# Linear attention on a Trainium2 chip: value and normaliser in one product, tokens on partitions, and a new order around FFN1

**Trace summary.** The page is one execution under the profiler, slowest core; times in us unless marked ns, Lnnn a source line. Parts: engine busy times, 40 slices in busy tenths (PEclk is TensorE's granted clock), DMA queues, the critical chain, the costliest instruction groups (busy, mean ns, idle before and its releaser), DMA issues.

```text
span 2382.2 us, 33928 instructions; the slowest of 8 cores (2373.3 to 2382.2 us)
## 1 busy us (share of the span) xinstructions
PE 2296.7 (96%) x11044; PEld 1048.0 (44%) x11044; DVE 1582.4 (66%) x2043; ACT 1223.5 (51%) x1569; POOL 123.2 (5%) x166
## 2 busy tenths in 40 slices
PE   5999999989998999999999999999999999999997
PEld 2444444434444444444444444444444444444443
DVE  5678987867677677777658888888884333235544
ACT  4647777766656555555556766666663000011222
POOL 1000000000000000000001110110110000000000
PEclk8999999999999999999999999999999999999999
DMA  8899899878864466676546666666665533366764
GB/s 260 261 267 260 254 261 264 257 237 268 286 208 148 174 239 241 235 251 225 191 150 223 217 235 214 235 235 212 234 206 198 184 133 133 121 218 236 265 238 168
DMA packets 95546, 526.53 MB, mean 221 GB/s; under 512 B 10576, under 2 KB 10704, under 8 KB 59536
## 3 DMA queue, kind: packets, MB, share of 16 engines
q1 hardware_dynamic: 71728, 405.60, 52.0%
q0 software_dynamic: 23648, 118.76, 14.5%
HBM read 439.12 MB, written 85.20 MB: 220 GB/s over the span
## 4 chain that ended last, share of the span: by engine, by line
PE 72%; DVE 8%; issue 7%; ACT 6%; DMA 5%; DVEq 0%; ACTq 0%; POOLq 0%; SPq 0%
PE psa L795 24%; PE psa L902 16%; PE psb L795 9%; PE psa L649 8%; PE psb L902 6%; PE psa L734 4%; DMA arena<-w2s 3%; PE psb L734 2%; DVE arena L1251 2%; DMA arena<-x 1%; ACT arena L1094 1%; PE psa L631 1%; DVE arena L1423 1%; DVE arena L1356 1%; DMA arena<-wv 1%
## 5 line engine op out<-in xcount | busy, mean ns | idle before, releaser
L795 PE MATMUL psa<-arena 128*128 128x512 f16 x3520 | 791.4, 380 | 21.7 <-ACT arena L1112 11.7
L795 PEld LDWEIGHTS psa<-arena 128*128 128x128 f16 x3520 | 341.3, 98 | 449.4 <-issue 50.9
L902 PE MATMUL psa<-arena 128*128 128x512 fp8e4 x1760 | 385.2, 379 | 0.7 <-ACT arena L1219 0.7
L795 PE MATMUL psb<-arena 128*128 128x512 f16 x1408 | 325.7, 379 | 0.0
L649 PE MATMUL psa<-arena 128*128 128x512 bf16 x1280 | 309.4, 379 | 2.1 <-DVE arena L1298 2.1
L902 PEld LDWEIGHTS psa<-arena 128*128 128x128 f16 x1760 | 172.2, 98 | 208.6 <-issue 1.3
L795 PEld LDWEIGHTS psb<-arena 128*128 128x128 f16 x1408 | 137.7, 98 | 165.7 <-issue 0.2
L649 PEld LDWEIGHTS psa<-arena 128*128 128x128 bf16 x1280 | 122.1, 98 | 140.4 <-issue 6.0
L1086 ACT ACTIVATE arena<-arena 128x2048 f16<-128x2048 f32 x86 | 171.8, 1998 | 1.0 <-DMA arena<-w1s 1.0
L1094 ACT ACTIVATE arena<-arena 128x2048 f16<-128x2048 f32 x86 | 171.7, 1996 | 0.0
L1125 ACT ACTIVATE arena<-arena 128x512 f32<-128x512 f32 x88 | 55.0, 625 | 213.6 <-DVE arena L1488 213.1
(11 more groups left out here) (145 smaller groups left out, 2512.3 us busy)
## 6 DMA issues: line engine op xcount, KB each, us to landing
arena<-w3s SPq DMA_DIRECT2D x88, 1024.0 KB, 6.0
arena<-w1s SPq DMA_DIRECT2D x90, 512.0 KB, 7.5
arena<-w2s SPq DMA_DIRECT2D x90, 512.0 KB, 6.2
arena<-w1s SPq DMA_DIRECT2D x43, 1024.0 KB, 6.7
arena<-w2s SPq DMA_DIRECT2D x43, 1024.0 KB, 6.4
arena<-hids SPq DMA_DIRECT2D x13, 2816.0 KB, 12.0
arena<-x POOLq DMA_DIRECT2D x32, 1024.0 KB, 8.8
hids<-arena POOLq DMA_DIRECT2D x44, 512.0 KB, 7.6
```

Source lines behind the costliest of these rows:

```text
L795: mm = pe.matmul(bank(dst), w[:, 128 * d:128 * d + 128], x(d), start=(first and d == 0), stop=(d == 7), skip_group_check=True)
L902: mm = pe.matmul(bank(dst), w, cb[sl][:, k], start=(first and k == 0), stop=(k == KP - 1), skip_group_check=True)
```

**Starting point.**

| | before |
|---|---|
| median of 3 runs | 2387.95 us |
| the profiled execution | 2383.75 us |
| its span, slowest core | 2382.2 us |
| spans of the 8 cores | 2373.3 to 2382.2 us |
| granted clock of TensorE, mean per core | 0.992 to 0.994 |
| PE, DVE, ACT busy | 96%, 66%, 51% of the span |
| share of PE in the chain that ended last | 72% |
| DMA | 526.53 MB, mean 221 GB/s |

**Computes.**

```python
# per core: x is [2048, 2048]; 16 query heads, 4 key/value heads, head size 128
xn = layernorm(x)
q, k, v = heads(xn @ Wq.T), heads(xn @ Wk.T), heads(xn @ Wv.T)
qf = elu(rope(q)) + 1                  # kf the same; each key head serves 4 query heads
def step(state, z, q_s, k_s, v_s):     # one token after the other
    state += outer(k_s, v_s)           # 128 x 128
    z += k_s
    return (q_s @ state) / (q_s @ z + 1e-6)
x = x + layernorm(attention @ Wo.T)
# FFN; tern(w) = clip(round(w / (mean|w| + 1e-8)), -1, 1)
h = sigmoid(xn2 @ tern(w1).T) * (xn2 @ tern(w2).T)       # 2048 -> 5632, xn2 = layernorm(x)
x = x + layernorm(h @ tern(w3).T)                        # 5632 -> 2048
```

**Patch.** Numerators and denominators come from the same products. Each block of values has a column of ones behind each key head (129 columns, filled by GpSimd at the start), the state is 128x129, and scores and queries are now the weights of the product while values and state move through: for each of the 4 query heads one product of 129 columns with the scores and one with the queries, with tokens on the partitions of the output. DVE adds the epsilon to 4 columns, takes 4 reciprocals a token and multiplies into an SBUF tile; TensorE turns that back with four 128x128 transposes at the end of the unit, and ACT copies the result to the queries' place, after its pieces of that unit. The step's products stand after 5 instead of 4 products of the unit. Some `gam` pieces go from DVE to ACT; their number, order and units stay. Around FFN1, the signs of the first weights get two buffers, two of their sums on DVE move one block later, the second sign of a strip goes ahead of the gates on ACT, and the sums of unit 3 go ahead of two of its additions on DVE.

```diff
@@ -114,7 +114,7 @@
                 gamma(("u", r), "A")
-            elif r >= LAG and r % 4 == 0:
+            elif r >= LAG and r % 2 == 0:
                 gamma(("u", r), "AA")
@@ -266,6 +266,12 @@
 
+        def heads(c0, n):
+            return psb[:, 0:684].rearrange("p (h c) -> p h c", c=171)[:, :, c0:c0 + n]
+
+        def turned():
+            return psb[:, 768:1024].bitcast(BF16)
+
         def bankh(k):
@@ -277,7 +283,8 @@
         kf_all = b16(KF, 4 * S).rearrange("p (g t) -> p g t", t=S)
-        v_all = b16(VT, NT * 512).rearrange("p (i o) -> p i o", o=512)
+        v_one = [b16(VT + 1032 * i if i < 15 else TMP + 3072, 516).rearrange("p (g o) -> p g o", o=129)
+                 for i in range(NT)]
         ring = [f32((RING if n < 4 else Q0 + 16384) + 4096 * n, 1024) for n in range(8)]
@@ -288,7 +295,7 @@
         sm = [b16(TMP + 8192 + 1024 * n, 512) for n in range(2)]
-        rc = f32(TMP + 10240, 512)
+        o_t = [b16(TMP + 10240 + 1024 * n, 512) for n in range(2)]
         cst_t = b16(FIX, 512)
@@ -304,6 +311,7 @@
         gsum = col[:, 16:19]
+        den, rden = col[:, 32:36], col[:, 36:40]
         thr = col[:, 20:26]
@@ -558,6 +567,8 @@
         def _(pool):
+            pool.memset(b16(VT, 15 * 516), 1.0)
+            pool.memset(b16(TMP + 3072, 516), 1.0).then_inc(v_set, 1)
             for i in range(NT):
@@ -670,10 +681,8 @@
                 kt = ktok[(j // 4) % 2][:, 128 * (i % 4):128 * (i % 4) + 128]
-                pe.matmul(bank(6, 0, 128), kt, v_all[:, i, 128 * g:128 * g + 128],
-                          start=(i == 0), stop=False, skip_group_check=True)
-                pe.matmul(bank(6, 128, 128), kt, ones,
-                          start=False, stop=False, skip_group_check=True).then_inc(t_sc, 1)
+                pe.matmul(bank(6, 0, 129), kt, v_one[i][:, g], start=(i == 0), stop=False,
+                          skip_group_check=True).then_inc(t_sc, 1)
 
@@ -681,16 +690,21 @@
                     pe.wait_ge(t_st, upd_count(j - 1))
-                pe.matmul(bank(4), v_all[:, i, 128 * g:128 * g + 128], sm[j % 2],
-                          start=True, stop=(i == 0))
-                if i > 0:
-                    pe.matmul(bank(4), st[(j - 1) % 2][:, 0:128], qchunk(g, i), start=False, stop=True)
-                after(pe, t_x, j)
-                mm = pe.matmul(bank(5), ones, sm[j % 2], start=True, stop=(i == 0))
-                if i > 0:
-                    mm = pe.matmul(bank(5), st[(j - 1) % 2][:, 128:256], qchunk(g, i),
-                                   start=False, stop=True)
+                for h in range(4):
+                    out = psb[:, 171 * h:171 * h + 129]
+                    mm = pe.matmul(out, sm[j % 2][:, 128 * h:128 * h + 128], v_one[i][:, g],
+                                   start=True, stop=(i == 0), skip_group_check=True)
+                    if i > 0:
+                        mm = pe.matmul(out, qchunk(g, i)[:, h], st[(j - 1) % 2][:, 0:129],
+                                       start=False, stop=True, skip_group_check=True)
                 mm.then_inc(t_nd, 1)
+
+            def turn(j):
+                pe.wait_ge(t_dv, j + 1)
+                for h in range(4):
+                    mm = pe.transpose(turned()[:, 128 * h:128 * h + 128],
+                                      o_t[j % 2][:, 128 * h:128 * h + 128], ident)
+                mm.then_inc(t_tr, 1)
 
@@ -713,10 +727,10 @@
                 j = r - LAG
-                unit_mms(r, 0, 4)
+                unit_mms(r, 0, 5)
                 if j >= 1:
                     num_den(j - 1)
-                unit_mms(r, 4, 8)
+                unit_mms(r, 5, 8)
                 if j >= 0:
@@ -727,6 +741,8 @@
                     rot(r - 1)
+                if j >= 1:
+                    turn(j - 1)
                 unit_mms(r, 14, 16).then_inc(a_p, 1)
@@ -987,7 +1004,9 @@
                 act.wait_ge(a_pv, i + 1)
-                act.copy(v_all[:, i], bank(i % 2)).then_inc(a_v, 1)
+                if i == 0:
+                    act.wait_ge(v_set, 1)
+                act.copy(v_one[i][:, :, 0:128], hv(bank(i % 2))).then_inc(a_v, 1)
 
@@ -1014,19 +1033,17 @@
 
-            def recip(j):
-                act.wait_ge(t_nd, j + 1)
-                after(act, t_o, j)
-                act.activation(rc, bank(5), AF.Ln, bias=eps_at).then_inc(t_ln, 1)
-                act.wait_ge(t_ln, j + 1)
-                act.activation(rc, rc, AF.Exp, scale=-1.0).then_inc(t_x, 1)
+            def evict_o(j):
+                act.wait_ge(t_tr, j + 1)
+                act.copy(qchunk(j // 16, j % 16), hv(turned())).then_inc(t_o, 1)
 
...
                     exp_r(r - 2)
+                place = ("u", r) if r < NU else ("t", r - NU)
+                use_pieces(place)
                 if r - LAG >= 1:
-                    recip(r - LAG - 1)
-                use_pieces(("u", r) if r < NU else ("t", r - NU))
+                    evict_o(r - LAG - 1)
 
@@ -1067,12 +1084,11 @@
                     act.wait_ge(g_thr, 1)
-                    act.wait_ge(t_x, 64)
                     act.wait_ge(t_o, 64)
...
                 act.activation(aw(0, n), land0[n % 2], AF.Sign, bias=thr[:, 2 * w:2 * w + 1])
-                after(act, p0_q, n)
-                act.activation(sgn2[:, 0:1024], land0[n % 2], AF.Sign,
+                after(act, p0_q, n - 1)
+                act.activation(sgn2[:, 1024 * (n % 2):1024 * (n % 2) + 1024], land0[n % 2], AF.Sign,
                                bias=thr[:, 2 * w + 1:2 * w + 2]).then_inc(p0_sgn, 1)
@@ -1185,10 +1201,10 @@
                     below3(2 * W3_AT[hc] + 1)
+                if u >= 4 and hc + 1 < NHC and q == 0:
+                    sign_b(nxt + 1)
                 gate2(u)
                 gate1(u)
-                if u >= 4 and hc + 1 < NHC and q == 0:
-                    sign_b(nxt + 1)
                 if u >= 3 and hc + 2 < NHC and q == 1:
@@ -1308,11 +1324,21 @@
                 after(dve, t_nd, j)
-                dve.tensor_copy(st[j % 2], bank(6, 0, 256)).then_inc(t_st, 1)
+                dve.tensor_copy(st[j % 2][:, 0:129], bank(6, 0, 129)).then_inc(t_st, 1)
+
+            def den_eps(j):
+                dve.wait_ge(t_nd, j + 1)
+                dve.tensor_scalar(den, heads(128, 1), EPS_ATT, None, OP.add).then_inc(t_dn, 1)
+
+            def den_recip(j):
+                dve.wait_ge(t_dn, j + 1)
+                dve.reciprocal(rden, den).then_inc(t_rc, 1)
 
             def attn_out(j):
-                dve.wait_ge(t_x, j + 1)
-                dve.tensor_tensor(qchunk(j // 16, j % 16), hv(bank(4)), hv(rc), OP.mult).then_inc(t_o, 1)
+                dve.wait_ge(t_rc, j + 1)
+                after(dve, t_tr, j - 1)
+                dve.tensor_tensor(hv(o_t[j % 2]), heads(0, 128), rden[:, :, None].to_broadcast([128, 4, 128]),
+                                  OP.mult).then_inc(t_dv, 1)
 
@@ -1323,9 +1349,14 @@
                     cos_sin(r - 1)
+                if j >= 1:
+                    den_eps(j - 1)
                 if 2 <= r <= NU + 1:
...
                     elu1(r - 2)
+                if j >= 1:
+                    den_recip(j - 1)
+                    attn_out(j - 1)
                 if 0 <= j < 64:
@@ -1334,8 +1365,6 @@
                     k_tokens(15)
-                if j >= 1:
-                    attn_out(j - 1)
                 use_pieces(("u", r) if r < NU else ("t", r - NU))
@@ -1415,7 +1444,7 @@
                 dve.wait_ge(p0_sgn, n + 1)
-                dve.tensor_tensor(aw(0, n), aw(0, n), sgn2[:, 0:1024], OP.add).then_inc(p0_q, 1)
+                dve.tensor_tensor(aw(0, n), aw(0, n), sgn2[:, 1024 * (n % 2):1024 * (n % 2) + 1024], OP.add).then_inc(p0_q, 1)
 
@@ -1454,6 +1483,9 @@
                 x1_tile(i - 1)
+                if i == 15:
+                    tern0(2)
+                    tern0(3)
                 stat_o(i, 0)
@@ -1469,9 +1501,9 @@
                     diffs0(i - 2)
-                if i in (13, 14):
-                    tern0(2 * (i - 13))
-                    tern0(2 * (i - 13) + 1)
+                if i == 13:
+                    tern0(0)
+                    tern0(1)
             sums(0, (0,))
@@ -1584,14 +1616,14 @@
                 c12(u)
+                if u == 3:
+                    tern(5)
+                    sums(2)
                 c11(u)
...
                     gam3(k)
-                if u == 3:
-                    tern(5)
-                    sums(2)
                 if hc in W3_AT and q == 1:
```

More of the change, by code:

```diff
@@ L368, in build_nc @@
         a_exp, a_min, a_fin = sem("a_exp"), sem("a_min"), sem("a_fin")
-        t_s, t_m, t_nd, t_ln, t_x = sem("t_s"), sem("t_m"), sem("t_nd"), sem("t_ln"), sem("t_x")
+        t_s, t_m, t_nd, t_dn, t_rc = sem("t_s"), sem("t_m"), sem("t_nd"), sem("t_dn"), sem("t_rc")
+        t_dv, t_tr, v_set = sem("t_dv"), sem("t_tr"), sem("v_ones")
         t_o, t_sc, t_st = sem("t_o"), sem("t_sc"), sem("t_st")
@@ L781, in _ @@
                         if i == 2:
```

(2 more changed lines are left out.)

**Outcome.** The kernel needs nearly the same time, 0.33% more.

The kernel after takes 2396.67 us (median of 5 runs, 2391.11 to 2399.4) against 2387.95 us: a ratio of 1.0033 [1.0019, 1.0046], some 8 us slower. The prediction was 2369 us, between 2354 and 2385. All ratios here leave disturbed runs out, while a median can hold some.

The account below looks back on a forecast made before the run. TensorE was taken as the bound in the attention units, though not a full one. Products 13 us + waits 7 - late pieces 5 + FFN1 entrance 4 = 19 us faster: 2369 us, 8 times in 10 between 2354 and 2385.

Parts of the forecast that it names:

- Attention's products: Attention steps: TensorE's own work falls from 0.98 to 0.77 us, 13 us in 64 steps, all on the path.
- Half of the 15.3 us of TensorE's waits: Attention: of TensorE's waits before the numerators (10.8 us) and the rotation (4.5 us), 7 us come back despite new short waits.
- 5 us off for pieces that come late: Attention units: 6% shorter, they want 275 GB/s where DMA carries about 260, so late pieces take 5 us off.
- The new order at the entrance of FFN1: Entrance of FFN1: TensorE waited 7.0 us for the weight sums; the new order may give back 4 us.
- The strongest way to the other side: Attention: DMA holds the pace and ACT's late copy holds TensorE 0.3 us or more a step; about 2392 us.

Follow-up runs that it names:

- light pieces: Kernels before and after, each `gam` piece summed over 64 of its 1024 columns, sum scaled by 16, loads unchanged: 2377.33 us before, 2377.92 us after, one profiled run each.

**Why the prediction was wrong.**

The forecast was 2369 us, 19 us faster; the kernel came out some 8 us slower (ratio 1.0033 [1.0019, 1.0046]).

Of these 27 us some 12 are the price of one moved pair of lines in FFN1 (without it the ratio is 0.9984), and 15 are what attention should have given and didn't.

**The main cause of the loss was in no term of the sum.** The change moves the second sign of a weight strip ahead of the two gates on ACT. That frees its landing buffer sooner, and the next 1 MB load is issued 2.3 us ahead of the store of the ternary W3 blocks instead of 3.4 us behind it. The store then lands in 5.5 to 7.8 us instead of 4.4 to 4.7. DVE, which needs the buffer back, waits for it (17.4 us in total on the worst core, 0 before), ACT waits for DVE, and TensorE for ACT, up to 1.8 us at a time instead of 0.7. That one move, put into the old kernel alone, made it slower, with a ratio of 1.0049 [1.0028, 1.007]; taken out of the new kernel alone, it left 0.9984 [0.9971, 0.9997], with FFN1 at 1089.5 us on every core instead of up to 1108.9. On the two cores of the new kernel where DVE never waited for the store, FFN1 took 1089.8 and 1089.5 us with the move in it. The prediction read the new order around FFN1 only for what it gives at the entrance. It put at nothing what an earlier free buffer would trigger, though FFN1 repeats the pattern in 22 stretches.

**Attention's products: 0.77 us a step instead of 0.98, 13 us in 64 steps.** The pitch was right (eight products in 0.45 us). The conclusion that all of it lies on the path was not. Where nothing else is late, three steps of four fell from 4.86 to 4.75 us only, by half of the forecast: the transposes back start 0.35 us behind the rotation's start instead of 0.22, as DVE's multiplication has only just ended. In the fourth, in which TensorE transposes a block of keys first, they start 0.22 us behind it, and that step fell by all of the forecast, from 5.08 to 4.84 us.

**Half of the 15.3 us of TensorE's waits, 7 us, come back.** They did not. On core 0 TensorE waited 10.8 us for DVE before the numerators and 4.5 us before the rotation. Afterwards it waited 11.7 us before the transposes, 13.3 us for ACT's copy and 2.5 us before the rotation. Numerators, DVE's division, the transposes and ACT's copy now form one chain through three engines within about a unit. A `gam` piece on DVE, 1.21 us, makes a step of 5.13 us, and together with the copy of a key block on DVE one of 5.37. With the pieces made light and their loads kept, both vanish (four steps of 5.10 us stay on each core read), and over the eight cores the median of the first 57 distances between steps is 277.8 us in the new kernel and 283.7 in the old one, against 289.4 and 289.1 with full pieces. Even where no late load holds TensorE the new kernel was no faster with full pieces: its first 22 distances took 107.6 us, the old ones 107.1. The last steps, without units between them, went from 26.7 and 28.5 us to 30.5 and 30.3 us on cores 0 and 4, because ACT's copy starts only behind the transposes and TensorE waits 0.93 us for it each time. So attention gained nothing: its part alone has a ratio of 1.001 [0.9998, 1.0022].

**5 us off for pieces that come late.** DMA did not hold the pace at 260 GB/s: with light pieces it carried 288 GB/s on core 4, where the new kernel had 264. But late pieces did cost, in both kernels. In the old one TensorE waits nowhere in the first 22 distances; of the 10.8 us before the numerators on core 0, 7.1 us are 12 waits that each come within 6 us behind a piece that had waited for its load, and the rest lies in the last steps. In the new one ACT's copy stands behind its pieces, and on all eight cores each of TensorE's waits for it ahead of the last steps (4.4 to 13.2 us a core) comes close behind a piece on ACT that had waited for its load. So much of what the prediction wanted back was the price of late loads, which the change does not touch.

**The new order at the entrance of FFN1 gives back 4 us of 7.0.** Right in kind, too small, and read wrongly: only 4.4 of the 7.0 us stood at the entrance. From the start of the last Wo product to that of FFN1's last one, core 0 took 1097.9 us before (739.4 to 1837.2) and 1091.4 with the move of the second sign alone taken out of the new kernel (742.1 to 1833.5), 6.5 us less; the ratios with attention's part alone (1.001) and with all but the moved sign (0.9984) lie some 6 us apart. The second wait, of 2.5 us for the same sums in unit 3, went too, and so did a stretch at a low clock. In the windows of core 0 around the entrance, first before, then after (clock before the DMA share):

```profile
746.00:756.00 10.00, 10.00 (x46) 5.04 (x46) 7.75 (x12) 6.16 (x8) 0.54 (x1) 0.71 0.21 86
```

```profile
746.00:756.00 10.00, 8.38 (x49) 4.01 (x50) 8.59 (x12) 5.51 (x8) 0.00 (x0) 1.00 0.30 103
```

Before, TensorE had stood 4.4 us and then ran partly at 1.2 GHz; afterwards it stood 1.6 and 1.5 us and kept 2.4 GHz.

**The strongest way to the other side is DMA pace and the late copy on ACT.** The copy was part of what ate attention's gain, but attention's part alone did not make the kernel slower by anything clear of noise. The early sign did.

What stays open: why the store is held up on some cores and not on others (0 to 17 us of waits in one run, other cores in other runs), though the load is issued 2.3 us ahead of it on all. No run moved the load without the sign, so that the load is what holds the store rests on the order of the issues and the landing times. By the Trainium skill, in "DMA: Bandwidth & Descriptors", "Queues, rings and completion order", each DMA engine takes turns between the queue rows that have work, a packet at a time. The longer landing, 5.5 to 7.8 us instead of 4.4 to 4.7, agrees with it: the store is on GpSimd's queue, the load on SyncE's.

**What to carry to other kernels.**

When an operation is moved forward on an engine, look at what it releases: a buffer that comes free sooner starts its next load sooner, and what that load meets is decided by the issue times of the other transfers, not by the engine that gained. When products are cut down at the price of a turn through other engines, count the chain's length in the unit where it must close, and look which long operations stand ahead of it in each engine's order, and which of them can be held up by a load. Stretches that repeat, with and without such an operation, show both prices in the trace at once.

**What the runs showed of the hardware.**

- Products of 129 columns with a new 128x128 weight tile each start 0.057 us apart (210.85, 210.90, ... 211.30), and behind four transposes with their weight loads the next product starts 0.22 us after the first of them (214.49, 214.71); the weight loads, listed with 97 ns, did not hold them.
- A copy of 512 columns and its handshake cost TensorE 1.3 us from the start of the transposes (506.56) to the next product (507.88) where nothing else stands between.
- In the last steps of attention some cores fell to the lower clock and others did not. On core 0, after waits of 1.09, 0.93 and 1.18 us within 6 us, the granted clock was 0.50 from 497 to 503 us, and 512-column products started 0.43 us apart; cores 1 to 3 kept 1.00 there. Timeline of PE, kernel after, core 0:

```profile
497.48 3.14 PE L750 MATMUL psa<-arena 128*128 128x512 bf16 x7 [1.18 <-DVE arena L1314]
...
504.83 0.81 PE L750 MATMUL psa<-arena 128*128 128x512 bf16 x3
```

- A fill of 128x7740 bf16 on GpSimd took 6.55 us and pushed its first load of x back by as much, and TensorE's first product by 6 us. By the first attention unit nothing of it was left (medians of the cores 108.6 us with the fill ahead of the load, 109.1 us behind it).
- A store of 448 KB on GpSimd's queue landed in 4.4 to 4.7 us where a 1 MB load on SyncE's queue was issued 3.4 us behind it, and in 5.5 to 7.8 us where the load was issued 2.3 us ahead.
